# Rows C read back by DMA like rows B, both decays in PSUM, and the start of a state-space layer by halves

### What does this kernel compute?

```python
x_in, z = split(x @ in_w.T)                      # 256 channels each
xc = silu(causal_conv1d(x_in, cw, cb))           # 4 taps
dt, Bm, Cm = split(xc @ xp_w.T)                  # 64, 16 and 16 rows
dt = softplus(dt @ dtp_w.T + dtp_b)              # 256 channels
def step(h, inp):
    dt_t, B_t, C_t, u_t = inp
    dA = jnp.exp(dt_t[..., None] * A)            # A = -exp(a_log), 256 x 16
    dBu = dt_t[..., None] * B_t[:, None, :] * u_t[..., None]
    h = dA * h + dBu
    return (h, jnp.einsum('bds,bs->bd', h, C_t))
y = (ys + u * Dp) * silu(z)
x = rmsnorm(mlp(y @ out_w.T) + residual, ln_w)
```

### Which lines change?

Rows of B and C together are stored to DRAM, and rows of C are read back spread over the partitions into a ring of four, which lies where the decays of half 1 lay. The decays of half 1 go to PSUM bank 1. The matmuls that spread C and the split of B and C into three bf16 parts are gone. The two products by which dt is made become one, with a 256 x 256 product of the weights that is made once per kernel. Input copy, convolution, Silu, the products, the absolute value, the last two operations of softplus, and the first addend of a layer are done half by half, each with its own signal. In the diff, functions that are only removed (`m_xp`, `m_bc` of VectorE, `spread`, `factors`) and the declarations of signals are cut.

```diff
@@ -149,8 +150,8 @@
         in_w = weight("in_w", [P, LAYERS, 2 * DI])
         conv_w = weight("conv_w", [P, LAYERS, HALVES, TAPS])
         conv_b = weight("conv_b", [P, LAYERS, HALVES])
-        xp_dt = weight("xp_dt", [P, LAYERS, HALVES, DTR])
-        xp_bc = weight("xp_bc", [P, LAYERS, HALVES, PARTS * 2 * DS])
+        xp_dt = weight("xp_dt", [DTR, LAYERS, DI])
+        xp_bc = weight("xp_bc", [P, LAYERS, HALVES, 2 * DS])
...
+        dt_w = sb("dt_w", [P, LAYERS, HALVES, DI])
...
-        dA = sb("dA", [P, 2, HALVES, CHUNK])
+        wide_tmp = sb("wide_tmp", [P, 2, HALVES, CHUNK])
         dBu = sb("dBu", [P, 2, HALVES, CHUNK])
-        sp_e, sp_d, sp_l = dA[:, 0], dA[:, 1], dBu[:, 0]
+        sp_e, sp_d, sp_l = wide_tmp[:, 0], wide_tmp[:, 1], dBu[:, 0]
+        c_row = wide_tmp[:, :, :, :].rearrange("p a b n -> p (a b) n")
         state = sb("state", [P, LAYERS, HALVES, DS])
-        y_tok, m1 = dA[:, 0], dA[:, 1]
+        y_tok, m1 = wide_tmp[:, 0], wide_tmp[:, 1]
...
+            def c_load(c, i):
+                l, s = divmod(i, DS)
+                if s < C_RING:
+                    sp.wait_ge(dt_ok.sem, dt_ok.at(c, 2 * (l + 1)))
+                else:
+                    sp.wait_ge(hc_ok.sem, hc_ok.at(c, i - C_RING + 1))
+                sp.dma_start(c_row[:, i % C_RING, 0:N(c)], t["bc_rows"][c * LAYERS + l, DS + s, 0:N(c)].partition_broadcast(P))\
+                    .then_inc(c_in[i % C_RING].sem, 16)
 
...
                     .then_inc(b_in[i % B_RING].sem, 16)
 
-            def m_exp(c, l):
-                sp.wait_ge(b_stored.sem, b_stored.at(c, 16 * (l + 1)))
+            def m_soft(c, l):
+                sp.wait_ge(bc_stored.sem, bc_stored.at(c, 16 * (l + 1)))
                 for s in range(B_RING):
                     b_load(c, l * DS + s)
+                for s in range(C_RING):
+                    c_load(c, l * DS + s)
 
             def scan(c, n):
                 l, s = divmod(n, DS + 1)
                 if s and s - 1 + B_RING < DS:
                     b_load(c, l * DS + s - 1 + B_RING)
+                if s and s - 1 + C_RING < DS:
+                    c_load(c, l * DS + s - 1 + C_RING)
 
...
                     last = pe.matmul(pm[:, j, 0:N(c)], in_w[:, l, j * P:(j + 1) * P], src[:, 0:N(c)], start=True, stop=True)
-                    if j % 2:
+                    if j != HALVES:
                         last.then_inc(in_ps.sem, 1)
 
...
+            def decay(c, _):
+                pe.wait_ge(pro_v.sem, 8)
+                for l in range(LAYERS):
+                    for j in range(HALVES):
+                        last = pe.matmul(pm[:, l, j * DI:(j + 1) * DI], xp_dt[:, l, j * P:(j + 1) * P], dtp_w[:, l, :],
+                                         start=True, stop=True)
+                    last.then_inc(pro_p.sem, 1)
 
             def m_dt(c, l):
-                pe.wait_ge(xp_dt_ok.sem, xp_dt_ok.at(c, l + 1))
+                pe.wait_ge(pro_a.sem, 5 + HPG)
+                pe.wait_ge(in_x.sem, in_x.at(c, 3 * (l + 1)))
                 pe.wait_ge(in_z.sem, in_z.at(c, l + 1))
                 for j in range(HALVES):
-                    last = pe.matmul(pm[:, 2 + j, 0:N(c)], dtp_w[:, l, j * P:(j + 1) * P], dtr[:, 0:N(c)], start=True, stop=True)
-                last.then_inc(dt_ps.sem, 1)
+                    pe.wait_ge(cv_ok.sem, cv_ok.at(c, 2 * l + j + 1))
+                    for m in range(HALVES):
+                        last = pe.matmul(pm[:, m, 0:N(c)], dt_w[:, l, j, m * P:(m + 1) * P], xc[:, j, 0:N(c)],
+                                         start=(j == 0), stop=(j == 1))
+                        if j:
+                            last.then_inc(dt_ps.sem, 1)
+                    last = pe.matmul(pm[0:2 * DS, 2, 0:N(c)], xp_bc[:, l, j, :], xc[:, j, 0:N(c)],
+                                     start=(j == 0), stop=(j == 1))
+                last.then_inc(bc_ps.sem, 1)
...
@@ -740,25 +758,13 @@
             def scan(c, n):
                 l, s = divmod(n, DS + 1)
                 i = l * DS + s
-                if s == 1:
-                    pe.wait_ge(bc_v.sem, bc_v.at(c, 5 * (l + 1)))
-                    pe.wait_ge(b_src_ok.sem, b_src_ok.at(c, l + 1))
-                    pe.wait_ge(sp_pos.sem, sp_pos.at(c, l + 1))
-                    pe.wait_ge(sp_abs.sem, sp_abs.at(c, l + 1))
-                if s:
-                    pe.wait_ge(hc_ok.sem, hc_ok.at(c, i - 1))
-                    spread(c, 1, DS + s - 1, c_ps)
+                if s == 2:
+                    pe.wait_ge(bc_src_ok.sem, bc_src_ok.at(c, l + 1))
...
-            def spread(c, bank, row, sem):
-
-                n = PARTS * 2 * DS
-                pe.matmul(pm[:, bank, 0:N(c)], sel_bc[:, row:row + 1].to_broadcast([n, P]), bc_p[:, 0:N(c)], start=True, stop=True)\
-                    .then_inc(sem.sem, 1)
...
             def decay(c, _):
                 act.wait_ge(late.sem, 16 * n_late)
                 act.activation(A_neg[:, :, :, :], A_neg[:, :, :, :], ACT.Exp).then_inc(pro_a.sem, 1)
+                for l in range(LAYERS):
+                    act.wait_ge(pro_p.sem, 3 + l)
+                    copy(dt_w[:, l, :, :], pm[:, l, :].rearrange("p (j n) -> p j n", j=HALVES)).then_inc(pro_a.sem, 1)
 
...
-                act.wait_ge(in_x.sem, in_x.at(c, 2 * l + 1))
-                act.wait_ge(in_ps.sem, in_ps.at(c, 2 * l + 1))
-                copy(xi[:, l, :, TAPS - 1:TAPS - 1 + N(c)], pm[:, 0:2, 0:N(c)]).then_inc(in_x.sem, 1)
+                act.wait_ge(in_x.sem, in_x.at(c, 3 * l + 1))
+                for j in range(HALVES):
+                    act.wait_ge(in_ps.sem, in_ps.at(c, 3 * l + 1 + j))
+                    copy(xi[:, l, j, TAPS - 1:TAPS - 1 + N(c)], pm[:, j, 0:N(c)]).then_inc(in_x.sem, 1)
+                act.wait_ge(in_ps.sem, in_ps.at(c, 3 * l + 3))
+                act.wait_ge(y_v.sem, y_v.at(c, Y_GATE * l))
+                act.activation(sz[:, :, 0:N(c)], pm[:, 2:4, 0:N(c)], ACT.Silu).then_inc(in_z.sem, 1)
...
             def m_silu(c, l):
-                act.wait_ge(cv_v.sem, cv_v.at(c, 8 * (l + 1)))
-                act.activation(xc[:, :, 0:N(c)], cv[:, :, 0:N(c)], ACT.Silu).then_inc(cv_ok.sem, 1)
-                act.wait_ge(in_ps.sem, in_ps.at(c, 2 * l + 2))
-                act.wait_ge(y_v.sem, y_v.at(c, 3 * l))
-                act.activation(sz[:, :, 0:N(c)], pm[:, 2:4, 0:N(c)], ACT.Silu).then_inc(in_z.sem, 1)
-
-            def m_bc(c, l):
-                act.wait_ge(xp_ps.sem, xp_ps.at(c, 2 * l + 1))
-                copy(dtr[:, 0:N(c)], pm[0:DTR, 0, 0:N(c)]).then_inc(xp_dt_ok.sem, 1)
-                act.wait_ge(xp_ps.sem, xp_ps.at(c, 2 * l + 2))
-                act.wait_ge(m1_ps.sem, m1_ps.at(c, l))
-                copy(b_src[:, 0:N(c)], pm[0:DS, 1, 0:N(c)]).then_inc(b_src_ok.sem, 1)
+                for j in range(HALVES):
+                    act.wait_ge(cv_v.sem, cv_v.at(c, 8 * l + (6, 8)[j]))
+                    act.activation(xc[:, j, 0:N(c)], cv[:, j, 0:N(c)], ACT.Silu).then_inc(cv_ok.sem, 1)
 
             def m_exp(c, l):
 
-                act.wait_ge(dt_ps.sem, dt_ps.at(c, l + 1))
                 act.wait_ge(sp_v.sem, sp_v.at(c, 5 * l))
                 for j in range(HALVES):
-                    last = act.activation(sp_d[:, j, 0:N(c)], pm[:, 2 + j, 0:N(c)], ACT.Abs, bias=dtp_b[:, l, j:j + 1])
-                last.then_inc(sp_abs.sem, 1)
-                act.wait_ge(sp_abs.sem, sp_abs.at(c, l + 1))
+                    act.wait_ge(dt_ps.sem, dt_ps.at(c, 2 * l + j + 1))
+                    act.activation(sp_d[:, j, 0:N(c)], pm[:, j, 0:N(c)], ACT.Abs, bias=dtp_b[:, l, j:j + 1]).then_inc(sp_abs.sem, 1)
+                act.wait_ge(sp_abs.sem, sp_abs.at(c, 2 * (l + 1)))
                 act.activation(sp_e[:, :, 0:N(c)], sp_d[:, :, 0:N(c)], ACT.Exp, scale=-1.0).then_inc(sp_a.sem, 1)
+
+            def m_bc(c, l):
+                act.wait_ge(bc_ps.sem, bc_ps.at(c, l + 1))
+                act.wait_ge(m1_ps.sem, m1_ps.at(c, l))
+                copy(bc_src[:, 0:N(c)], pm[0:2 * DS, 2, 0:N(c)]).then_inc(bc_src_ok.sem, 1)
+
+            def m_soft(c, l):
                 act.wait_ge(sp_a.sem, sp_a.at(c, 2 * l + 1))
                 act.activation(sp_l[:, :, 0:N(c)], sp_e[:, :, 0:N(c)], ACT.Ln, bias=1.0).then_inc(sp_a.sem, 1)
 
...
                     act.wait_ge(pro_v.sem, 9)
-                    factors(c, i)
+                    decay0(c, i)
+                    decay1(c, i)
                 if s + 1 < DS:
-                    factors(c, i + 1)
-
...
+            def decay0(c, i):
                 l, s = divmod(i, DS)
-                act.wait_ge(scan_ok.sem, scan_ok.at(c, max(i - 1, 0)))
-                act.activation(dA[:, i % 2, 1, 0:N(c)], dt[:, 1, 0:N(c)], ACT.Exp, scale=A_neg[:, l, 1, s:s + 1])\
-                    .then_inc(dA1_ok.sem, 1)
+                if s == 0:
+                    act.wait_ge(dt_ok.sem, dt_ok.at(c, 2 * l + 1))
                 act.wait_ge(scan0_ok.sem, scan0_ok.at(c, i))
```

(136 more changed lines are left out.)

58 lines of the change are left out of this document (13 added, 45 removed).

### What does the profiler show before the change?

The page is one execution under the profiler, slowest core; times in us unless marked ns, Lnnn a source line. Parts: engine busy times, 40 slices in busy tenths (PEclk is TensorE's granted clock), DMA queues, the critical chain, the costliest instruction groups (busy, mean ns, idle before and its releaser), DMA issues.

```text
span 1695.1 us, 17217 instructions
## 1 busy us (share of the span) xinstructions
PE 1256.8 (74%) x5737; PEld 695.5 (41%) x5737; DVE 1233.1 (73%) x2016; ACT 570.3 (34%) x1253; POOL 406.4 (24%) x208
## 2 busy tenths in 40 slices
PE   5999964889677973689867895479967796766264
PEld 2774422457433431346633442245643343233142
DVE  4547759955699668985589876995659966793693
ACT  1432232244433223325343233224343232332331
POOL 3000006600053012820043100750014200360360
PEclk9759976786689986897769997789659997675655
DMA  6002211100012121200012111110012120110110
GB/s 193 2 1 66 66 50 38 63 1 1 26 62 64 51 59 38 81 7 1 16 39 78 49 52 57 44 32 1 1 37 62 58 58 23 57 44 0 50 50 7
DMA packets 49273, 71.43 MB, mean 42 GB/s; under 512 B 7745, under 2 KB 29793, under 8 KB 49057
## 3 DMA queue, kind: packets, MB, share of 16 engines
q1 hardware_dynamic: 47072, 69.28, 13.4%
q10 hardware_dynamic: 2112, 1.05, 0.2%
HBM read 69.00 MB, written 1.31 MB: 41 GB/s over the span
## 4 chain that ended last, share of the span: by engine, by line
PE 45%; DVE 30%; issue 13%; ACT 5%; POOL 3%; DVEq 0%; POOLq 0%; ACTq 0%
DVE hs L1412 7%; DVE hs L1409 5%; PE pa L645 4%; PE pa L630 4%; PE pa L647 4%; PE pa L476 4%; PE pa L546 4%; PE pa L680 3%; PE pm L735 2%; PE pa L574 2%; DVE rot L1243 2%; POOL dBu L1560 2%; DVE yT L1351 2%; DVE rot L1252 2%; PE pm L708 2%
## 5 line engine op out<-in xcount | busy, mean ns | idle before, releaser
L1560 POOL TENSOR_TENSOR dBu<-du,b_row 128x1024 f32<-128x1024 f32 x128 | 318.4, 2487 | 196.2 <-DVE hs L1412 192.4
L970 ACT ACTIVATE pm<-dt,w_a_neg 128x512 f32<-128x512 f32 x128 | 88.4, 690 | 351.7 <-DVE hs L1409 351.4
L760 PE MATMUL pm<-bc_p,w_sel_bc 96*128 96x512 bf16 x128 | 59.4, 464 | 179.8 <-DVE hs L1421 176.0
L1412 DVE TENSOR_TENSOR_SCAN hs<-dA,state,dBu 128x512 f32<-128x512 f32 x128 | 179.3, 1401 | 0.0
L1409 DVE TENSOR_TENSOR_SCAN hs<-pm,state,dBu 128x512 f32<-128x512 f32 x128 | 163.3, 1276 | 21.8 <-POOL dBu L1560 21.8
L735 PE MATMUL pm<-w_ident,hs 128*128 128x128 f32 x1024 | 164.0, 314 | 0.0
L1421 DVE TENSOR_TENSOR hs<-hs,pm 128x1024 f32<-128x1024 f32 x128 | 156.3, 1221 | 5.8 <-PE pm L760 1.4
L735 PEld LDWEIGHTS pm<-w_ident,hs 128*128 128x128 f32 x1024 | 148.2, 165 | 25.9 <-issue 18.3
L894 ACT ACTIVATE rot<-pa 128x512 f32<-128x512 f32 x132 | 78.1, 592 | 218.5 <-PE pa L645 211.2
L1243 DVE SCALAR_TENSOR_TENSOR rot<-rot,pa 128x512 f32<-128x512 f32 x132 | 90.2, 683 | 69.5 <-ACT rot L894 69.3
L630 PE MATMUL pa<-prob,ring 128*128 128x512 f32 x256 | 131.1, 594 | 4.6 <-DVE prob L1254 4.6
(11 more groups left out here) (253 smaller groups left out, 2031.0 us busy)
## 6 DMA issues: line engine op xcount, KB each, us to landing
b_row<-b_rows SPq DMA_DIRECT2D x128, 256.0 KB, 3.2
ring<-in_experts SPq DMA_DIRECT2D x128, 192.0 KB, 2.3
tab<-in_tab SPq DMA_DIRECT2D x4, 1024.0 KB, 5.7
xin<-in_x SPq DMA_DIRECT2D x4, 256.0 KB, 2.9
w_expert_w<-in_expert_w SPq DMA_DIRECT2D x1, 1024.0 KB, 6.4
out_y<-fin ACTq DMA_DIRECT2D x4, 256.0 KB, 2.2
w_wq<-in_wq SPq DMA_DIRECT2D x1, 512.0 KB, 4.1
w_wk<-in_wk SPq DMA_DIRECT2D x1, 512.0 KB, 4.6
```

The lines of the kernel that those rows point to most:

```text
L1412: dve.tensor_tensor_scan(hs[:, i % 3, 1, 0:N(c)], dA[:, i % 2, 1, 0:N(c)], dBu[:, i % 2, 1, 0:N(c)], state[:, l, 1, s:s + 1], ALU.mult, AL ...
L1560: alone(dbu_ok, c, i + 1, pool.tensor_tensor(dBu[:, i % 2, :, 0:N(c)], du[:, :, 0:N(c)], b_row[:, i % B_RING, 0:N(c)].unsqueeze(1).to_broa ...
```

### How long did it take before?

| | before |
|---|---|
| time, median of 3 runs (lowest, highest) | 1703.91 us (1699.72, 1712.42) |
| time of the profiled execution | 1696.91 us |
| its span | 1695.1 us |
| TensorE busy | 1256.8 us, 74% |
| VectorE busy | 1233.1 us, 73% |
| ScalarE, GpSimd busy | 570.3 us, 406.4 us |
| granted TensorE clock, mean | 0.799 |
| chain that ended last | TensorE 45%, VectorE 30%, issue 13%, ScalarE 5%, GpSimd 3% |
| DMA queue of loads and stores | 69.28 MB, 13.4% of 16 engines |
| a B row from issue to landing | 3.2 us, 256 KB |

### What happened to the run time?

Change in run time: -1.4%.

The changed kernel takes 1682.5 us (median of 4 runs, 1676.27 to 1684.34) against 1706.45 us before (4 runs): a ratio of 0.9856, 95% interval 0.9828 to 0.9885, or 24 us less. The forecast was 1647 us.

The account below looks back on a forecast made before the run. VectorE was taken as the limit during state steps, a serial chain ahead of them. Savings of 16, 20 and 34 us summed to 70, taken as 57 for other waits: 1647 us, range 1608 to 1690.

Parts of the forecast that it names:

- the multiply by C stays at 1.22 us: In each state step, the multiply by C was taken to stay at about 1.22 us.
- The strongest way to the other side: C read from SBUF beside GpSimd, or arriving late, costs each multiply 0.7 us more: 90 us back, about 1737 us.
- The scan of half 1: State steps: with its decay read from PSUM, 1276 instead of 1401 ns, 128 times, saving 16 us of VectorE.
- The selector matmul: State steps: 464 ns each, 59.4 us in all, leaves TensorE; a third counted as gain, 20 us.
- The start of a layer: Chain before each layer's steps: 8 us saved in 2 of 8 layers, 3 us in the other 6, 34 us.

### Why was the prediction wrong?

The forecast was faster by 57 us; the kernel became faster by 24 us (1706.45 to 1682.5). The direction was right, the sum too large. The time lies inside the range that was given, 1608 to 1690 us, near its slow end.

**The main cause of the outcome.** VectorE sets the pace of the state steps (busy 98% of them before, 96% after), and the change took only 5 us of work from it. The mean scan of half 1 fell from 1401 to 1258 ns (18.3 us in all) and the three-part split of B and C went (23.2 us), but the multiply by C took 30.8 us more (mean 1221 to 1462 ns) and the last sum of softplus 11.6 us more (9.8 to 21.4 us). These four come to 1 us more; the other 6 us less lie in small operations. In chunks 0 to 2, where all slow multiplies stand, VectorE's work did not fall at all (926.0 and 926.4 us) and the gain was 3.0 us. The last chunk, with no attention beside it and no slow multiply, gained 26.9 us, most of it less idle time in the starts of its two layers. So nearly the whole gain came from a sixth of the kernel's span.

**The step that failed first: the multiply by C stays at 1.22 us.** The sum held its growth at nothing; it was 30.8 us. It kept its 1.22 us in 104 of 128 steps. C moved from PSUM to SBUF, so the multiply has two SBUF inputs, and one that starts while GpSimd's addend runs is held until the addend ends: 2.51 us, 1.09 of it after the addend. In the first layers of chunks 0 to 2 GpSimd's additions for q and k of the next chunk's attention (1.26 us each) push the addend onto the multiply; the slow multiplies stand there alone, 24 in all. In the kernel before, with only that operand moved to SBUF and no load added, the time rose by 64 us. In the changed kernel, with the q/k additions cut to 16 columns, the multiply fell to a mean of 1289 ns, chunks 0 to 2 became 20.6 us shorter, and the time was 1649.0 us. That this is close to the forecast 1647 is chance, as that kernel also leaves out 25 us of GpSimd's work. Of the 33 us between the forecast gain and the measured one, this term can make up most by its size (30.8 us; 22 us of it came back with the short additions); other terms below missed too, in both directions, so the match is no exact account.

The Trainium skill, in "SBUF — State Buffer", section "SBUF: two separate sides", says that VectorE and GpSimd share one pair of ports, which is an exclusive lock: a VectorE operation with two SBUF inputs and a GpSimd operation that reads SBUF exclude each other, and whichever starts first holds the pair for its whole instruction. The traces agree: with the multiply first by 0.09 us it took 1.23 us and the addend 3.35 instead of 2.35 us; with the addend first the multiply took 2.51 us. The same section says that a DMA cannot be slowed by a compute operation, nor the reverse. The 128 added loads of C rows are no cause here either: no idle time before the multiply is put down to one, and with the q/k additions cut short the multiply sped up though the loads were the same.

**The strongest way to the other side** named the meeting of the multiply and GpSimd in SBUF as one of two reasons, with 0.7 us per multiply and 90 us in all. That one came, at 0.24 us on average. It was sized for all 128 steps; it struck the 24 in which the addend was still running.

**The scan of half 1**, 16 us forecast for a decay read from PSUM instead of SBUF, came to 18.3 us, but not for that reason. An undisturbed scan takes the same from either place (median 1259 ns before, 1257 after). The mean of 1401 ns before came from 34 scans of up to 3.27 us that were held by GpSimd in the same way as the multiply is now. The conflict was thus already in the trace of the kernel before; the change took it off the scan (18.3 us) and put it on the multiply (30.8 us) and the last sum of softplus (11.6 us). The size was right by luck, since it was read from a mean that held the waiting.

**The selector matmul**, 20 us for a third of 59.4, was too much. In the state steps, where it ran, VectorE stood idle only 13.7 us in all before the change, so it can hardly have given 20. TensorE's busy time fell by 18.1 us only, and its wait for the multiply grew by 36.8 us (176.0 to 212.8). With the state steps changed alone, so with this matmul gone, the mean scan lower and the split gone, the kernel took 1703.4 us, by its ratio 5 us less. Work of an engine that waits for VectorE at every step bought next to nothing.

**The start of a layer**, 8 us in each of the two starts that nothing hides and 3 us in each of the others, 34 in all. To the first whole addend the last chunk's second layer took 27.0 instead of 35.6 us, as forecast; but the first scan waits only for half of it, and the two starts of the last chunk became 12.0 and 11.3 us shorter. The other six became 6.5 to 11.4 us shorter, 57 us together, and nearly all of that was lost behind them: their state steps became 43 us longer and the rest of chunks 0 to 2 11 us. Of the 43 us, 31 are the slow multiplies; attention and expert work that the shorter starts no longer hold is another part. The start changed alone gave 5 us (1701.0 us): the starts lost 44 us of idle time and the state steps behind them gained 25. The step that failed is the sizing of a stage by itself.

**What stays open.** Each half alone gave about 5 us and both gave 24. With the state steps changed alone VectorE was 13.2 us less busy, but outside the first stretch it stood idle 10.3 us more, most of it in the starts, where the split had filled waiting time (8.8 us): 3 us were left. The last chunk adds up: 6.9 us with the steps alone, 16.5 with the start alone, 26.9 with both. Chunks 0 to 2 do not: each half alone made them longer, by 3.8 and 7.7 us, and both together made them 3.0 us shorter. Why is not shown. The intervals of the halves, 0 to 10 us each, leave part of it to noise, and each of these stretches is read from one execution.

### What carries over to other kernels?

Before an operand of VectorE moves from PSUM to SBUF, look whether the operation then has two SBUF inputs, and at what GpSimd does at the moment it starts; the median of the operation does not show it, the mean and the maximum do. Look at median and maximum in the profile before as well: a mean well above the median (1401 and 1259 ns here) is waiting and not the price of the operand's place. If the two must meet, let VectorE start first where VectorE is the limit. Judge what a shorter stage is worth by the idle time of the limiting engine in all stages together, since a fixed order of merged work gives it back in the next one.
